# x2's ReLU moved to ScalarE, the last tile's blocks summed by TensorE, and a new schedule of slots and owners

**Profile.** The page is one execution under the profiler, slowest core; times in us unless marked ns, Lnnn a source line. Parts: engine busy times, 40 slices in busy tenths (PEclk is TensorE's granted clock), DMA queues, the critical chain, the costliest instruction groups (busy, mean ns, idle before and its releaser), DMA issues.

```text
span 112.7 us, 1647 instructions; the slowest of 8 cores (111.1 to 112.8 us)
## 1 busy us (share of the span) xinstructions
PE 98.3 (87%) x481; PEld 79.4 (70%) x481; DVE 92.6 (82%) x231; ACT 66.3 (59%) x213; POOL 73.7 (65%) x52
## 2 busy tenths in 40 slices
PE   4999239999529999999899999599999999999792
PEld 4776137866227898888688686388988886888691
DVE  3030899979999889799999999999958999999811
ACT  4004402579408484999766799577679968771010
POOL 1777893007987897589869887717938879991000
PEclk9999955799955699999999999999999999999999
DMA  2885599200001000000000008500000000000000
GB/s 35 217 155 152 109 304 285 61 0 0 0 2 15 3 3 3 3 0 0 3 9 0 0 6 217 170 3 0 6 0 3 3 0 0 0 0 0 0 6 0
DMA packets 3389, 4.99 MB, mean 44 GB/s; under 512 B 1123, under 2 KB 2211, under 8 KB 3380
## 3 DMA queue, kind: packets, MB, share of 16 engines
q1 hardware_dynamic: 2740, 4.72, 15.8%
q0 software_dynamic: 640, 0.17, 1.5%
HBM read 4.88 MB, written 0.00 MB: 43 GB/s over the span
## 4 chain that ended last, share of the span: by engine, by line
DVE 44%; PE 34%; issue 9%; DMA 7%; ACT 3%; POOL 1%; DVEq 0%
DVE sums L804 15%; DVE prod L706 11%; PE x_bank L462 8%; DVE x_sum L746 7%; DMA gathered<-table,row_idx 5%; PE y_banks_S L510 3%; PE y_banks_S L511 3%; PE y_banks_S L515 3%; PE y_banks_V L510 3%; DVE prod L715 3%; PE y_banks_V L515 2%; PE y_banks_V L511 2%; PE turn_bank L432 2%; DVE w_lo L290 2%; ACT scaled L644 2%
## 5 line engine op out<-in xcount | busy, mean ns | idle before, releaser
L644 ACT ACTIVATE scaled<-y_banks_S,x 128x128 f32<-128x128 f32 x176 | 48.6, 393 | 5.4 <-PE y_banks_S L515 4.9
L804 DVE SCALAR_TENSOR_TENSOR sums<-y_banks_V,x,sums 128x128 f32<-128x128 f32 x116 | 32.1, 341 | 0.8 <-PE y_banks_V L515 0.7
L362 POOL DMA_INDIRECT gathered<-table,row_idx x20 | 20.7, 1033 | 5.3 <-issue 4.6
L383 POOL TENSOR_TENSOR pool_sum<-scaled 128x1024 f32<-128x1024 f32 (+1 forms) x8 | 18.1, 2263 | 8.3 <-ACT scaled L644 8.0
L510 PE MATMUL y_banks_S<-w_hi,x_hi 128*128 128x512 f32 x45 | 19.6, 436 | 0.3 <-DVE w_lo L290 0.2
L383 POOL TENSOR_TENSOR pool_sum<-pool_sum,scaled 128x1024 f32<-128x1024 f32 (+1 forms) x8 | 15.8, 1981 | 3.8 <-ACT scaled L644 2.8
L511 PE MATMUL y_banks_S<-w_lo,x_hi 128*128 128x512 f32 x45 | 18.1, 403 | 0.0
L515 PE MATMUL y_banks_S<-w_hi,x_lo 128*128 128x512 f32 x45 | 18.0, 400 | 0.0
L706 DVE TENSOR_TENSOR prod<-x 128x546 f32<-128x546 f32 (+1 forms) x16 | 16.5, 1069 | 0.2
L510 PE MATMUL y_banks_V<-w_hi,x_hi 128*128 128x512 f32 (+1 forms) x35 | 14.5, 414 | 1.1 <-DVE sums L804 0.7
L515 PE MATMUL y_banks_V<-w_hi,x_lo 128*128 128x512 f32 (+1 forms) x35 | 13.9, 396 | 0.0
(11 more groups left out here) (73 smaller groups left out, 133.4 us busy)
## 6 DMA issues: line engine op xcount, KB each, us to landing
w_f<-w_t SPq DMA_DIRECT2D x4, 512.0 KB, 6.3
wt<-w_top SPq DMA_DIRECT2D x2, 512.0 KB
w_sum<-w_a SPq DMA_DIRECT2D x1, 448.0 KB
w_other<-w_b SPq DMA_DIRECT2D x1, 448.0 KB
w_f<-w_t SPq DMA_DIRECT2D x1, 448.0 KB
gathered<-table,row_idx POOLq DMA_INDIRECT x20, 4.7
ident_f<-ident SPq DMA_DIRECT2D x1, 64.0 KB, 3.4
b_rows<-b SPq DMA_DIRECT2D x1, 64.0 KB
```

What stands on the lines that cost most here:

```text
L362: nc.gpsimd.indirect_dma_start(out=gathered[:, n, :], out_offset=None, in_=table, in_offset=bass.IndirectOffsetOnAxis(ap=row_idx[:, n:n + ...
L383: nc.gpsimd.tensor_tensor(to, one, other, ALU.add).then_inc(pool_step, 1)
L644: last = nc.scalar.activation(to[:, f * S:(f + 1) * S], y_bank["S"][n % RING["S"]][:, f * S:(f + 1) * S], ACT.Copy, scale=x0[:, t, first + ...
L804: nc.vector.scalar_tensor_tensor(out=acc, in0=y, scalar=x, in1=b2_rows[:] if start else acc, op0=ALU.mult, op1=ALU.add).then_inc(acc_done, 1)
```

**Timings so far.**

| what | before |
|---|---|
| time, median of 3 runs (lowest to highest) | 116.96 us (114.9 to 117.49) |
| the profiled execution, time | 114.61 us |
| its span, slowest core (all cores) | 112.8 us (111.1 to 112.8) |
| TensorE (PE) busy | 98.3 us, 87% |
| VectorE (DVE) busy | 92.6 us, 82% |
| ScalarE (ACT) busy | 66.3 us, 59% |
| GpSimd (POOL) busy | 73.7 us, 65% |
| VectorE accumulations, 116 of 128x128 | 32.1 us |
| ScalarE scalings, 176 of 128x128 | 48.6 us |
| chain that ended last | VectorE 44%, TensorE 34%, issue 9%, DMA 7% |

**Reference program.**

```python
def _cin_layer(x0, xk, W, b):
    out = jnp.einsum('bhd,bmd,shm->bsd', xk, x0, W) + b[None, :, None]
    return jax.nn.relu(out)
# e: 512 x 39 x 16, gathered from 39 tables; W1: 128 x 39 x 39, W2: 128 x 128 x 39
x1 = _cin_layer(e, e, W1, b1)
x2 = _cin_layer(e, x1, W2, b2)
z = jnp.concatenate([x1.sum(axis=-1), x2.sum(axis=-1)], axis=-1)
h = jnp.concatenate([z, dense_ctx], axis=1)               # 512 x 272
h = jnp.maximum(h @ W_top1 + b_top1, 0.0)                 # 512
h = jnp.maximum(h @ W_top2 + b_top2, 0.0)                 # 256
y = h @ W_top3
```

**Change tried.** ScalarE applies x2's ReLU for all tiles, with a slot table of its own. For the last tile TensorE adds the nine partial blocks in PSUM by multiplying each with the identity, which also turns the result; ScalarE applies the ReLU there and VectorE reduces over the components straight into p2_t. The first half of the top layer's early matmuls is issued at slot 78. GpSimd waits for tile 1's products before its first split of W2. The owners of the banks (35 V and 45 S before, 37 and 43 after) and the slots of all steps are new. The idle matmuls at the head stay 28 and 4; those of the tail (14 and 3) are gone.

```diff
-OWNERS = ["SVSVSSVSVV", "SSVVSSSVVS", "SSVVSSSVVS", "SSVVSSSVVS",
-          "SSVVSSSVVS", "SSVVSSSVVS", "SVSVSVSVSV", "SVSVSVSVSV"]
+OWNERS = ["VVVSVSSSSV", "SSVVSSVVVS", "SVSSVSVSSV", "SVVSVSSVSS", "SSSVSSVVVS", "VVSVVSSSSV", "SSVVVVSSSV", "VVSSVVSSVS"]
...
-POOL_FIRST = [("rows", 0), ("rows", 1), ("rows", 2), ("w2", 0), ("rows", 3),
+POOL_FIRST = [("rows", 0), ("rows", 1), ("rows", 2), ("products", 1), ("w2", 0), ("rows", 3),
               ("w2", 3), ("w2", 4), ("rows", 4)]
-W2_LOW_AT = {1: 0, 2: 1}
-W2_HIGH_AT = {3: 0, 4: 0}
+W2_LOW_AT = {1: 0, 2: 0}
+W2_HIGH_AT = {3: 1, 4: 1}
...
-PREPARED_AT = {
-    2: {"x0": [-1], "product": [-1], "turn": [-1, 3], "high": [0, 2], "low": [0, 1]},
-    3: {"x0": [1], "product": [1], "turn": [7, 11], "high": [4, 9], "low": [4, 10]},
-    4: {"x0": [11], "product": [13], "turn": [16, 21], "high": [16, 20], "low": [16, 19]},
-    5: {"x0": [19], "product": [20], "turn": [26, 31], "high": [26, 27], "low": [26, 28]},
-    6: {"x0": [31], "product": [33], "turn": [36, 40], "high": [35, 37], "low": [36, 39]},
-    7: {"x0": [40], "product": [40], "turn": [46, 50], "high": [45, 47], "low": [46, 48]},
-}
-LAYER1_AT = {1: [12, 13, 13, 14, 14], 2: [31, 32, 32, 33, 34], 3: [51, 52, 53, 54, 56]}
-X1_AT, X1_LO_AT, X1_COPY_AT = {1: 14, 2: 34, 3: 55}, {1: 15, 2: 35, 3: 55}, {1: 18, 2: 36, 3: 59}
-P1_AT = [4, 26, 45, 64]
-FOLD_AT = [14, 26, 36, 46, 58, 66, 76]
-SUM_AT = [24, 45, 47, 67, 67, 78]
-WARM_UP, WARM_ON = 28, 4
-WARM_LAST, WARM_P2 = 14, 3
+PREPARED_AT = {2: {"x0": [-1], "product": [-1], "turn": [0, 2], "high": [1, 3], "low": [0, 0]}, 3: {"x0": [1], "product": [1], "turn": [7, 13], "high": [7, 10], "low": [3, 10]}, 4: {"x0": [8], "product": [16], "turn": [17, 21], "high": [19, 22], "low": [17, 19]}, 5: {"x0": [19], "product": [23], "turn": [26, 30], "high": [27, 29], "low": [26, 29]}, 6: {"x0": [30], "product": [34], "turn": [36, 41], "high": [36, 39], "low": [36, 43]}, 7: {"x0": [40], "product": [43], "turn": [43, 48], "high": [42, 48], "low": [44, 50]}}
+LAYER1_AT = {1: [9, 14, 15, 16, 16], 2: [31, 31, 34, 35, 36], 3: [47, 50, 51, 51, 54]}
+X1_AT = {1: 17, 2: 38, 3: 51}
+X1_LO_AT = {1: 16, 2: 37, 3: 56}
+X1_COPY_AT = {1: 22, 2: 38, 3: 59}
+P1_AT = [8, 46, 57, 62]
+FOLD_AT = [17, 26, 35, 50, 54, 69, 75]
+RELU_AT = [20, 35, 40, 53, 69, 73, 79]
+SUM_AT = [25, 41, 46, 69, 73, 77, 79]
+H1_AT = 78
+WARM_UP, WARM_ON, WARM_L1 = 28, 4, 0
+WARM_SUM, WARM_H1, WARM_H2 = 0, 0, 0
...
-    short = [owner[t].index("V") if t < LAST else owner[t].rindex("V") for t in range(TILES)]
+    short = [owner[t].index("V") if t < LAST else owner[t].rindex("S") for t in range(TILES)]
...
+        last_bank = x1_bank[:, 0:P]
...
             for step, n in POOL_FIRST:
                 if step == "rows":
                     gather_tile(n)
+                elif step == "products":
+                    pool.wait_ge(product_done, (n + 1) * PRODUCTS)
                 else:
                     pool.wait_ge(w2_hi_done, n + 1)
...
             def sum_over_d(t):
-                pe.wait_ge(fold_step, 2 * (t + 1))
-                at = SUM_AT[t] if t < len(SUM_AT) else TILES * BANKS
-                read = 1 + sum(parts[0] < at for parts in LAYER1_AT.values())
-                assert not any(parts[0] < at <= parts[-1] for parts in LAYER1_AT.values())
+                pe.wait_ge(x2_done, t + 1)
+                at = SUM_AT[t]
+                read = 1 + sum(parts[-1] <= at for parts in LAYER1_AT.values())
+                assert not any(parts[0] <= at < parts[-1] for parts in LAYER1_AT.values())
                 pe.wait_ge(x1_done, read)
                 pe.wait_ge(x1_lo_done, read)
                 nc.tensor.matmul(p2_bank[:, t * TILE_ROWS:(t + 1) * TILE_ROWS], x2[t % X2_RING][:], sel[:, 0:TILE_ROWS],
...
+                    if slot == H1_AT:
+                        h1_early(0)
...
+            def h1_early(half):
+                pe.wait_ge(top_in, 16 * TOP_DMAS)
+                pe.wait_ge(p1_done, UNITS)
+                if half == 0:
+                    pe.wait_ge(pair_lo_done, TILES * len(PIECES))
+                else:
+                    pe.wait_ge(acc_done, accs_by(v_banks - RING["V"]))
+                for i in range(half * T1 // 2, (half + 1) * T1 // 2):
+                    units = slice(i * P, (i + 1) * P)
+                    nc.tensor.matmul(h1_block(i), wt1[:, 0, units], p1_t[:], start=(i % (T1 // 2) == 0), stop=False,
+                                     skip_group_check=True)
+                    nc.tensor.matmul(h1_block(i), wt1_ctx[:, units], ctx_sb[:], start=False, stop=False,
+                                     skip_group_check=True)
+            def sum_last():
+                every = sums[LAST % 2]
+                accs = [every[:, i, :] for i in range(V_SUMS)]
+                total = [every[:, i, :] for i in range(TOTAL.start, TOTAL.stop)]
+                ends = [every[:, i, :] for i in range(LAST_BANKS.start, LAST_BANKS.stop - SHORT)]
+                blocks = ends + accs + total
+                pe.wait_ge(p2_done, 1)
+                for i, block in enumerate(blocks):
+                    if i < len(ends):
+                        pe.wait_ge(last_scaled, i + 1)
+                    if i == len(ends):
+                        pe.wait_ge(acc_done, accs_until(TILES))
+                    if i == len(ends) + len(accs):
+                        pe.wait_ge(pool_step, pool_until(TILES))
+                    last = nc.tensor.matmul(last_bank, block, ident_f[:], start=(i == 0), stop=(i == len(blocks) - 1))
+                last.then_inc(x2_full, 1)
+            def stay_warm(bank, count):
                 for _ in range(count):
-                    nc.tensor.transpose(bank[:, 0:P], ident_f[:], ident_f[:])
+                    nc.tensor.matmul(bank, w2_hi[:, 0:P], w2_hi[:, 0:BANK], start=True, stop=True)
...
-            pe.wait_ge(top_in, 16 * TOP_DMAS)
-            pe.wait_ge(p1_done, UNITS)
-            pe.wait_ge(pair_lo_done, TILES * len(PIECES))
-            pe.wait_ge(acc_done, accs_by(v_banks - RING["V"]))
-            for i in range(T1):
-                units = slice(i * P, (i + 1) * P)
-                nc.tensor.matmul(h1_block(i), wt1[:, 0, units], p1_t[:], start=(i % (T1 // 2) == 0), stop=False,
-                                 skip_group_check=True)
-                nc.tensor.matmul(h1_block(i), wt1_ctx[:, units], ctx_sb[:], start=False, stop=False,
-                                 skip_group_check=True)
-            for t in range(len(SUM_AT), LAST):
-                sum_over_d(t)
-            keep_warm(x1_bank, WARM_LAST)
-            sum_over_d(LAST)
-            pe.wait_ge(scaled_done, s_banks)
-            keep_warm(row_bank, WARM_P2)
-            pe.wait_ge(p2_done, 1)
+            h1_early(1)
+            sum_last()
+            pe.wait_ge(scaled_done, s_banks - LAST_IN_FOLD)
+            pe.wait_ge(last_scaled, FIELDS_IN_BANK - SHORT)
+            stay_warm(row_bank, WARM_SUM)
+            pe.wait_ge(p2_done, 2)
...
+            def relu_x2(t):
+                act.wait_ge(fold_step, t + 1)
+                after(act, p2_full, t - X2_RING + 1)
+                nc.scalar.activation(x2[t % X2_RING][:], x2_sum[t % 2][:], ACT.Relu).then_inc(x2_done, 1)
...
+                    if slot in RELU_AT:
+                        relu_x2(RELU_AT.index(slot))
...
                             to[:, f * S:(f + 1) * S], y_bank["S"][n % RING["S"]][:, f * S:(f + 1) * S],
                             ACT.Copy, scale=x0[:, t, first + f:first + f + 1])
-                    last.then_inc(scaled_done, 1)
+                        if n == s_banks - 1:
+                            last.then_inc(last_scaled, 1)
+                    if n < s_banks - 1:
+                        last.then_inc(scaled_done, 1)
...
+            act.wait_ge(x2_full, 1)
+            nc.scalar.activation(x2[LAST % X2_RING][:], last_bank, ACT.Relu).then_inc(x2_done, 1)
...
-            def sum_blocks(to, t, blocks):
-                return nc.vector.tensor_reduce(to, sums[t % 2][:, blocks, :].rearrange("p a s -> p s a"), AX.X, ALU.add)
             def fold(t):
                 dve.wait_ge(acc_done, accs_until(t + 1))
                 dve.wait_ge(pool_step, pool_until(t + 1))
-                blocks = slice(0, TOTAL.stop)
-                if t == LAST and LAST_IN_FOLD:
-                    dve.wait_ge(scaled_done, banks_until("S", t + 1))
-                    blocks = slice(0, LAST_BANKS.stop)
-                sum_blocks(x2_sum[t % 2][:], t, blocks).then_inc(fold_step, 1)
-                dve.wait_ge(fold_step, 2 * t + 1)
-                after(dve, p2_full, t - X2_RING + 1)
-                nc.vector.tensor_scalar(x2[t % X2_RING][:], x2_sum[t % 2][:], 0.0, None, ALU.max).then_inc(fold_step, 1)
+                after(dve, x2_done, t - 1)
+                nc.vector.tensor_reduce(x2_sum[t % 2][:], sums[t % 2][:, 0:TOTAL.stop, :].rearrange("p a s -> p s a"),
+                                        AX.X, ALU.add).then_inc(fold_step, 1)
```

(28 more changed lines are left out.)

**Effect.** Faster: a run takes 4.9% less time than it did.

The changed kernel took 109.46 us (median of ten runs, 108.89 to 111.14). The kernel before took 115.0 us over ten runs; the 116.96 us known at first was the median of the first three of them. The ratio of the two is 0.951 (95% interval 0.948 to 0.954): 4.9% or 5.5 us faster. All ratios leave out the runs in which the cores of a die show a lower granted clock and the time is some per cent longer, so they are not quite the quotients of the medians.

The account below looks back on a forecast made before the run. In the body it took both VectorE (busy 9.88 of 10 us) and TensorE (9.70) to bind. Terms -1.8 - 0.7 + 0.5 - 1.0 = -3.0 us took 116.96 to 113.9 us, 8 in 10 between 111.0 and 116.8.

Parts of the forecast that it names:

- Head: At the start, GpSimd's first weight split waits behind tile 1's products, freeing tile 0's products: 1.8 us gained.
- A shorter gap ahead of tile 3's turn: TensorE's 2.86 us idle before tile 3's turn shrinks but does not vanish, three V banks coming first: 0.7 us gained.
- The body: VectorE hands seven relus to ScalarE (-1.7 us) and takes nine more fields (+2.5): net +0.8, counted as 0.5 us lost.
- The tail: Six fp32 matmuls, relu, reduction and hand-offs (2.4 us) replace 3.39 us before the top layer's last-half matmuls: 1.0 us gained.
- The strongest counter-case: Tile 0's three V banks fill VectorE's ring, TensorE stops at slot 4, clock falls, body carries 2.5 us more: 119.5 us.

**Why the prediction's direction was right and its size and time were wrong.**

The prediction gave 113.9 us, with 111.0 to 116.8 as its range; the kernel took 109.46. Two errors, of 2.0 and 2.5 us, add up.

**The start.** It counted 3.0 us down from 116.96, the median of three runs. Over ten runs the kernel before takes 115.0 us. The same 3.0 us from there give 112.0.

**The gain.** It said 3.0 us; 5.5 were measured. Step by step:

- *Head, 1.8 us, because GpSimd's first weight split waits for tile 1's products: right.* Median start of the first layer-2 matmul 23.2 us before, 21.5 after. With that wait alone taken out it starts at 23.4, and the ratio goes from 0.951 to 0.965. The first products take 1.04 us, and 3.23 when they meet the split. The Trainium skill, "SBUF — State Buffer", section "Who interferes with whom", says that a VectorE instruction with two SBUF inputs contends with a GpSimd instruction that reads SBUF, and that one of them blocks fully; the trace agrees, 3.23 being close to 1.04 plus the split's 2.08. The delayed split now meets VectorE's split of W1, as expected (1.72 us for 0.96), without costing the head.
- *A shorter gap ahead of tile 3's turn, 0.7 us: right in kind, half its size.* The gap of 2.86 us vanished, and with it the granted clock of 0.63 from 34 to 40 us, now 1.00 on the same stretch. Tile 0 became 1.5 us shorter. Without GpSimd's wait it is as short, and so it is with the old code under the new owners and slots: this is the schedule's work.
- *The body, 0.5 us lost because VectorE gives up ReLUs of 0.25 us and takes nine fields of 0.28: the step that failed.* Tiles 1 to 6 became 2.5 us shorter. It counted VectorE's instructions at their undisturbed length and left the waits inside them out of the sum. The row for the products said 18.6 us in sixteen instructions whose undisturbed pairs take 1.04 us, 8.3 us in all: 10 us of waiting for GpSimd. Of these, 9.1 went: 2.1 at the head and 3.3 in tile 3's products, which the two steps above had counted, and 3.7 in the products of tiles 4 to 7, made while tiles 1 to 4 are worked on (8.2 us before, 4.5 after). The row for the ReLUs said 0.48 us each, not 0.25: the seven that left VectorE had taken 3.6 us there on the slowest core and up to 5.9 on others, not 1.7. Against that the fields added 2.4 us as reckoned (32.0 to 34.4). So VectorE lost some 5 us of its load where 0.8 more was expected.
- *The tail, 1.0 us through TensorE's sum: wrong in cause.* From the last layer-2 matmul to the top layer's last half it went from 6.0 to 4.2 us, but about 1.4 us of that is half of the top layer's early matmuls, moved ahead of the last two banks, so some 0.4 us remain. With the last tile folded and rectified on VectorE again the kernel took 109.58 us (0.953): TensorE's sum is worth nothing measurable. The prediction measured from VectorE's last accumulation, and from there it grew, 3.4 to 3.8 us: nine blocks stood behind it and not six (2.27 us, at the 0.25 us each that was reckoned), and they started 0.76 us late, behind the other early matmuls. What shrank is VectorE's lag, which had set the old tail: its last accumulation ended 2.6 us after TensorE's last layer-2 matmul and now ends 0.4 us after it.

**The main cause.** VectorE hardly waits any more for GpSimd's instructions in SBUF: its products and ReLUs took 23.8 to 26.3 us per core before, and the products, all that is left of them there, 10.9 us after. The whole gain needs both halves of the change. With x2's ReLU alone moved to ScalarE the old kernel gained 2.0% (113.08 us), and 1.5 of the 2.5 us of tiles 1 to 6; with owners, slots and GpSimd's wait alone it gained nothing (115.45 us at best, against 114.84 in the same rounds); the changed kernel with only that ReLU back on VectorE gained nothing either (115.36 us, 0.999). There the ReLUs waited themselves (0.73 us each), and tile 5's products, now later, met an addition of GpSimd, which held a 24-element step of 0.18 us for 3.1. That happened on six of its eight cores, and tiles 2 and 3 lasted 22.0 to 22.2 us on these and 19.2 on the two others, in one execution of one program. With the ReLU on VectorE in a form that never waited (0.43 us each) the kernel still took 114.41 us (0.992); when GpSimd in addition waited for those products, the step took 0.18 us again and the kernel 111.4 us (0.968). Of the 4.1% between 0.951 and 0.992 that one meeting thus carries about 2.5%; the 1.6% that remain fit VectorE's own longer work (3.0 us of ReLUs) but are not shown to be that alone. Each is uncertain by about 1%. The same section of the Trainium skill says that `tensor_reduce` on trn2 never contends and that `tensor_scalar` can; the runs agree, at 0.43 us for each reduction and 0.73 on average for the old form.

The strongest counter-case, three V banks first filling VectorE's ring so that TensorE stops at slot 4, did occur but briefly: 0.94 us of idle there, and the clock held.

What stays open: a meeting made on purpose in the changed kernel did not occur when its products were delayed by 0.74 us, so the cost of one is shown by removal and by cores with and without it. How what the schedule gives divides between owners and slots was not tried. Nor was the old order of owners at the end: with the ReLU alone moved, tile 7 and the tail took 12.3 us on the median core, the changed kernel takes 13.3.

**What to carry to other kernels.**

Before summing an engine's instructions, compare each group's mean with its shortest member of the same shape: what lies between was here waiting hidden as work, and a schedule can win it back or lose it though the work stays the same. When VectorE and GpSimd both work in SBUF, decide the order of their long instructions by a wait or use forms that do not meet; one wait of GpSimd was worth 1.4% at the head, and another about 2.5% in the kernel whose ReLU is a reduction on VectorE. Where the tail hangs on an engine that lags, relieve the engine before rewriting the tail.

**What the runs showed of the hardware beyond that.**

- A wait can be far longer than the instruction that suffers it: 24 elements on each partition, 0.18 us alone, took 3.07 us. It began 0.61 us ahead of the addition by the records and ended with it. With the ReLU on VectorE in its old form the same step began 0.60 or 0.61 us ahead on all eight cores, and took 3.1 us on six and 0.18 on two; in the kernel with delayed products it began together with the addition on three cores and took 0.18. The recorded starts do not tell who gets through first.
- One gap of 1.17 us on TensorE near the end of a tile, with small matmuls ahead of it and one bank and small matmuls behind it, was enough in the new code under the old schedule for the clock to fall to the lower of its two levels, 1.2 of 2.4 GHz. On the slowest core it stayed there for the 15 us that were left; sixteen matmuls of 64 columns took 3.62 us for 2.00. That run was 4.2% slower than the kernel before, although its last layer-2 matmul ended only 1.4 us later (102.2 and 100.8 us, median core). The changed kernel, with no idle matmuls in its tail and a gap of 0.78 us there, kept 1.00 on its slowest core, but fell to 0.50 on two others. The length of one gap does not decide it: in the kernel before, a gap of 2.86 us ahead of tile 3's turn brought the clock down on seven cores, and on the eighth it held through the same gap. The Trainium skill, "TensorE: Matmul & The Clock Gate", section "Part 1: The HAM clock gate", says that the lower level is the default and that activity releases it. The tail after the gap of 1.17 us agrees in part: on six cores the clock rose again between 107.8 and 109.8 us, on two with the same matmuls it did not.
